# Moving attention matmuls inside layers 4, 6 and 7 of a pipelined audio tower

### What is the reference?

```python
# token mixer, 8 layers
up   = relu(a + shift_r(up)   @ W2.T + b2)
down = relu(a + shift_l(down) @ W2.T + b2)
miu  = relu(c + (shift_r(up) @ W4.T + b4) + (shift_l(down) @ W4.T + b4))
# attention, one step per token
m_next = max(lf + m, li); i_s = exp(li - m_next); f_s = exp(lf + m - m_next)
M = f_s * M + i_s * outer(vt, kt); n = f_s * n + i_s * kt
h = sigmoid(op) * (M @ qt) / max(abs(n . qt), 1e-6)      # then RMS norm, norm_scale
# tower
h = tok(x)
h = h + attn(layernorm(h))
h = h + ffn(layernorm(h))     # 8 experts, softmax weights from the mean over sequences
```

### Which lines change?

In full turns alone (`full`), instructions change places; none is added or taken away.

- Layer 4: the projection p = 4 is issued between the input terms of banks 0 and 1.
- Layer 6: scores (4, 5) are issued at that place; the second half of layer 6 comes behind the second norm's variance matmuls.
- Layer 7: projection 5 is issued between its halves; scores (6, 7) move behind the first input terms of the final sum.
- Final sum: three first parts, then the second parts of bank 0, the last first part, the transposes of the values, both denominators, and the second parts of bank 1.
- ScalarE: relu 6 is split around the second norm's logarithms; its exponentials follow the second half.
- VectorE: the first running maximum comes behind the update of HH.

```diff
--- before.py
+++ after.py
@@ -557,9 +557,9 @@
             nc.scalar.preload_act_table_set(LN_EXP)
             act.wait_ge(cleared, 13)
 
-            def relu(it, k):
-
-                for j in range(4) if k in ON_ACT else (0, 2):
+            def relu(it, k, js=range(4)):
+
+                for j in js if k in ON_ACT else (0, 2):
                     act.wait_ge(s["mix_mm"], 32 * it + 4 * k + j + 1)
                     nc.scalar.activation(U3[:, 2 * j:2 * j + 2, 1:T + 1], rowsof(TB[j][:, :]), ACT.Relu)\
                         .then_inc(s["relu_a"], 1)
@@ -636,6 +636,7 @@
                 gm, ga, gl = (it - G, a - G, l - G) if plain else (it, a, l)
                 last = it == G and not plain
                 last_late = it == G + 1 and not plain
+                full = mix and att and late and not plain
                 if plain:
                     settle(act, it, mix, att, late)
                 if mix:
@@ -741,18 +742,24 @@
                         act.wait_ge(s["m_out"], SB * a + 2 * h + 2)
                         nc.scalar.activation(RS_FS[:, hs(h)], MR[:, hs(h)], ACT.Exp, bias=REF, scale=-1.0)\
                             .then_inc(s["e2_out"], 1)
-                if mix:
-                    relu(it, 6)
+                def second_factor():
+                    for h in range(2):
+                        act.wait_ge(s["rs2_ln"], 2 * l + h + 1)
+                        nc.scalar.activation(RSL[:, hs(h)], RSL[:, hs(h)], ACT.Exp, scale=-0.5)\
+                            .then_inc(s["rs2_out"], 1)
+
+                if mix:
+                    relu(it, 6, range(2) if full else range(4))
                 if it == 1:
                     deviations()
                 if late:
                     for h in range(2):
                         act.wait_ge(s["var2_mm"], 2 * l + h + 1)
                         nc.scalar.activation(RSL[:, hs(h)], QB[2 + h][:, :], ACT.Ln, bias=TOK_EPS).then_inc(s["rs2_ln"], 1)
-                    for h in range(2):
-                        act.wait_ge(s["rs2_ln"], 2 * l + h + 1)
-                        nc.scalar.activation(RSL[:, hs(h)], RSL[:, hs(h)], ACT.Exp, scale=-0.5)\
-                            .then_inc(s["rs2_out"], 1)
+                if full:
+                    relu(it, 6, (2, 3))
+                if late:
+                    second_factor()
                 if last:
                     ahead_h1(4)
                     ahead_h2(3)
@@ -883,6 +890,22 @@
                             bank_sum(it, k, j, late)
                     for j in (2 * p, 2 * p + 1):
                         inputs(k, j, buf, late)
+
+            def first_pair(it, k, buf, late, between=None):
+
+                bank_sum(it, k, 0, late)
+                bank_sum(it, k, 1, late)
+                inputs(k, 0, buf, late)
+                if between:
+                    between()
+                inputs(k, 1, buf, late)
+
+            def second_pair(it, k, buf, late):
+
+                bank_sum(it, k, 2, late)
+                bank_sum(it, k, 3, late)
+                inputs(k, 2, buf, late)
+                inputs(k, 3, buf, late)
 
             def project(a, l, p, late):
 
@@ -970,32 +993,43 @@
                                    AT[:, SB * k + n, T:T + C], start=False, stop=True)
                 mm.then_inc(s["av_mm"], 1)
 
+            def final_inputs(it, p, buf):
+
+                relu_done(pe, it, 7, p)
+                for j in (p, p + 2):
+                    r = j // 2
+                    pe.matmul(TB[p][half[r], :], w_in[D * r:D * r + KC, 1, :],
+                              XB[D * r:D * r + KC, buf, 512 * j:512 * j + 512], start=True, stop=False)
+
+            def part_sum(j, r, late, stop):
+                down = r ^ turned[j, 8, late]
+                return pe.matmul(TB[j % 2][half[j // 2], :], w4T[half[r], :],
+                                 U3[half[r], 2 * j:2 * j + 2, 2 * down:2 * down + T], start=False, stop=stop)
+
+            def first_sums(it, js, late):
+
+                for j in js:
+                    relu_done(pe, it, 7, j)
+                    part_sum(j, j // 2, late, False).then_inc(s["fin_first"], 1)
+
+            def second_sums(it, p, late):
+
+                pe.wait_ge(s["fin_first"], 4 * it + 3 + p)
+                part_sum(p, 1, late, True)
+                part_sum(p + 2, 0, late, True).then_inc(s["fin_mm"], 1)
+
             def final(it, buf, late, between=None, beside=None):
 
 
                 for p in range(2):
-                    relu_done(pe, it, 7, p)
-                    for j in (p, p + 2):
-                        r = j // 2
-                        pe.matmul(TB[p][half[r], :], w_in[D * r:D * r + KC, 1, :],
-                                  XB[D * r:D * r + KC, buf, 512 * j:512 * j + 512], start=True, stop=False)
-
-                def part_sum(j, r, stop):
-                    down = r ^ turned[j, 8, late]
-                    return pe.matmul(TB[j % 2][half[j // 2], :], w4T[half[r], :],
-                                     U3[half[r], 2 * j:2 * j + 2, 2 * down:2 * down + T], start=False, stop=stop)
-
-                for j in range(4):
-                    relu_done(pe, it, 7, j)
-                    part_sum(j, j // 2, False).then_inc(s["fin_first"], 1)
+                    final_inputs(it, p, buf)
+                first_sums(it, range(4), late)
                 if between:
                     between()
-                pe.wait_ge(s["fin_first"], 4 * it + 4)
                 for p in range(2):
                     if beside:
                         beside(p)
-                    part_sum(p, 1, True)
-                    part_sum(p + 2, 0, True).then_inc(s["fin_mm"], 1)
+                    second_sums(it, p, late)
 
             def experts_in(t, banks, done):
                 F = t // EP
@@ -1092,9 +1127,12 @@
                 if last_late:
                     ahead_step(7)
                 if att and not plain:
-                    for p in range(2, 5):
+                    for p in range(2, 4 if full else 5):
                         project(a, l, p, late)
-                if mix:
+                if full:
+                    first_pair(it, 4, buf, late, lambda: project(a, l, 4, late))
+                    second_pair(it, 4, buf, late)
+                elif mix:
                     layer(it, 4, buf, late)
                 if att and not plain:
                     scores(a, (0, 1))
@@ -1111,9 +1149,11 @@
                         center(QB[2 + h], h, hh(gl, h), s["l2c_mm"])
                 if last_late:
                     ahead_in(N_AHEAD - 1)
-                if att and not plain:
+                if att and not plain and not full:
                     scores(a, (4, 5))
-                if mix:
+                if full:
+                    first_pair(it, 6, buf, late, lambda: scores(a, (4, 5)))
+                elif mix:
                     layer(it, 6, buf, late)
                 if late:
                     for h in range(2):
@@ -1122,7 +1162,12 @@
                             mm = pe.matmul(QB[2 + h][half[r ^ h], :], mean_mat[half[r], D * r:D * r + D], SQL[half[r], hs(h)],
                                            start=True, stop=True)
                         mm.then_inc(s["var2_mm"], 1)
-                if att and not plain:
+                if full:
+                    second_pair(it, 6, buf, late)
+                    first_pair(it, 7, buf, late)
+                    project(a, l, 5, late)
+                    second_pair(it, 7, buf, late)
+                elif att and not plain:
                     scores(a, (6, 7))
                     project(a, l, 5, late)
                 if last_late:
@@ -1130,7 +1175,7 @@
                 if last:
                     ahead_step(4)
                     ahead_step(5)
-                if mix:
+                if mix and not full:
                     layer(it, 7, buf, late)
                 def turn_values():
                     for h in range(2):
@@ -1171,7 +1216,18 @@
                             pe.wait_ge(rec, J * REC + 2)
                             pe.matmul(QB[0][:, :], sel, K[:, hs(h)], start=True, stop=True)
                             pe.matmul(QB[1][:, :], sel, Q[:, hs(h)], start=True, stop=True).then_inc(bcast_mm, 1)
-                if mix:
+                if full:
+                    final_inputs(it, 0, buf)
+                    scores(a, (6, 7))
+                    final_inputs(it, 1, buf)
+                    first_sums(it, range(3), late)
+                    second_sums(it, 0, late)
+                    first_sums(it, (3,), late)
+                    turn_values()
+                    denominator(0)
+                    denominator(1)
+                    second_sums(it, 1, late)
+                elif mix:
                     final(it, buf, late, *((turn_values, denominator) if att and not plain else ()))
                 if att and not plain:
                     for n in range(SB):
@@ -1574,7 +1631,8 @@
 
                 if att and not plain:
```

(3 more changed lines are left out.)

### What does the profiler show before the change?

The page is one execution under the profiler, slowest core; times in us unless marked ns, Lnnn a source line. Parts: engine busy times, 40 slices in busy tenths (PEclk is TensorE's granted clock), DMA queues, the critical chain, the costliest instruction groups (busy, mean ns, idle before and its releaser), DMA issues.

```text
span 550.7 us, 11823 instructions
## 1 busy us (share of the span) xinstructions
PE 522.3 (95%) x4698; PEld 236.5 (43%) x4698; DVE 413.0 (75%) x711; ACT 373.6 (68%) x663; POOL 143.3 (26%) x156
## 2 busy tenths in 40 slices
PE   6999999999999999999999999898799999999993
PEld 5534455454454454454454453444333333333330
DVE  6428989957967967966966967996378888866674
ACT  1558779759869859859859858966555455555550
POOL 9400111140160160160160160260032231322120
PEclk8899999999999999999999999999999999999998
DMA  3440000000000000000000000000002121121212
GB/s 64 96 100 2 1 23 1 2 23 2 1 23 1 2 23 2 1 23 2 1 1 2 1 2 1 0 2 2 1 2 39 20 39 30 30 39 21 39 21 43
DMA packets 41145, 10.03 MB, mean 18 GB/s; under 512 B 39669, under 2 KB 39837, under 8 KB 41085
## 3 DMA queue, kind: packets, MB, share of 16 engines
q1 hardware_dynamic: 39941, 8.32, 8.3%
q0 software_dynamic: 768, 0.69, 0.6%
q10 hardware_dynamic: 376, 0.21, 0.2%
HBM read 4.62 MB, written 4.59 MB: 17 GB/s over the span
## 4 chain that ended last, share of the span: by engine, by line
PE 72%; DVE 17%; issue 4%; ACT 4%; DMA 1%; ACTq 0%; DVEq 0%
PE TB L871 12%; PE QB L1248 10%; PE TB L1005 9%; PE TB L1013 5%; PE QB L1013 4%; PE QB L926 4%; PE QB L906 4%; PE TB L985 3%; PE TB L853 3%; PE QB L933 3%; PE QB L950 3%; PE TB L933 2%; DVE U L1360 2%; ACT LF_UT L686 2%; DVE AT L1391 2%
## 5 line engine op out<-in xcount | busy, mean ns | idle before, releaser
L871 PE MATMUL TB<-U,w2T 64*64 64x512 f32 x896 | 144.9, 605 | 0.3 <-ACT U L564 0.3
L564 ACT ACTIVATE U<-TB 128x512 f32<-128x512 f32 x176 | 96.6, 596 | 41.5 <-PE TB L853 41.1
L795 ACT ACTIVATE E<-TB,bn_t 128x512 f32<-128x512 f32 x106 | 67.0, 683 | 63.3 <-PE TB L1005 63.3
L853 PE MATMUL TB<-X,w_in 42*64 42x512 bf16 x512 | 75.7, 386 | 3.7 <-DMA X<-x_parts_by_row 2.2
L1005 PE MATMUL TB<-XN,fw 64*64 64x512 f32 x512 | 69.1, 592 | 1.5 <-ACT E L572 1.5
L871 PEld LDWEIGHTS TB<-U,w2T 64*64 64x64 f32 x896 | 49.4, 135 | 38.3 <-issue 17.9
L1360 DVE TENSOR_SCALAR U<-TB 128x512 f32<-128x512 f32 x80 | 52.4, 683 | 15.6 <-PE TB L853 15.6
L906 PE MATMUL QB<-XC_IS,wproj 64*64 64x512 f32 x384 | 61.8, 604 | 1.5 <-ACT LI L695 1.0
L1248 PE MATMUL QB<-E,fwo 64*64 64x512 f32 x216 | 55.9, 590 | 0.8 <-DVE E L1700 0.8
L1248 PE MATMUL QB<-E,fwo_sw 64*64 64x512 f32 x216 | 55.2, 590 | 0.0
L489 POOL TENSOR_TENSOR RSL<-HR,RSL 128x512 f32<-128x512 f32 x14 | 18.0, 1307 | 132.9 <-ACT RSL L713 132.9
(11 more groups left out here) (260 smaller groups left out, 953.6 us busy)
## 6 DMA issues: line engine op xcount, KB each, us to landing
result<-V SPq DMA_DIRECT2D x64, 64.0 KB, 1.8
X<-x_parts_by_row SPq DMA_DIRECT2D x45, 48.0 KB
XN<-in_ffn_v SPq DMA_DIRECT2D x2, 256.0 KB, 4.6
XN<-in_ffn_g SPq DMA_DIRECT2D x2, 256.0 KB, 7.7
x_parts_by_row<-XN SPq DMA_DIRECT2D x3, 112.0 KB, 2.8
fw<-in_ffn_W POOLq DMA_DIRECT2D x2, 128.0 KB, 4.0
XN<-in_x SPq DMA_DIRECT2D x1, 224.0 KB, 2.7
X<-x_parts_by_row ACTq DMA_DIRECT2D x3, 48.0 KB
```

The source lines that it names most:

```text
L564: nc.scalar.activation(U3[:, 2 * j:2 * j + 2, 1:T + 1], rowsof(TB[j][:, :]), ACT.Relu)\
L795: nc.scalar.activation(H1[(N_AHEAD + i) % 2][:, k, :], TB[k][:, :], ACT.Relu, bias=bn_t[:, 0, p:p + 1]).then_inc(b["h1"], 1)
L853: mm = pe.matmul(TB[j][half[out_half], :], w_in[D * r:D * r + KA, 0, :], XB[D * r:D * r + KA, buf, 512 * j:512 * j + 512], start=(k == 0), ...
L871: pe.matmul(TB[j][half[r ^ (j in SWAPPED[k, late])], :], w2T[half[r], D * r:D * r + D], U3[half[r], 2 * j:2 * j + 2, 2 * down:2 * down + T ...
```

### How fast was the old version?

| | before |
|---|---|
| device time, median of 3 (lowest to highest) | 556.18 us (554.29 to 556.71) |
| the profiled execution's own time | 552.57 us |
| its span in the trace | 550.7 us |
| TensorE (PE) busy | 522.3 us (95%) |
| VectorE (DVE) busy | 413.0 us (75%) |
| ScalarE (ACT) busy | 373.6 us (68%) |
| GpSimd (POOL) busy | 143.3 us (26%) |
| chain that ended last, by engine | PE 72%, DVE 17%, issue 4%, ACT 4% |

### What happened to the run time?

The edit saved 1.3% of the run time.

| | before | changed |
|---|---|---|
| device time, median (lowest to highest) | 556.44 us (554.29 to 559.4, 4 runs) | 549.53 us (549.07 to 550.49, 4 runs) |
| ratio of the two, 95% interval | | 0.9874 (0.9826 to 0.9922) |
| profiled execution: its time, its span | 552.57, 550.7 us | 549.23, 547.5 us |
| TensorE, VectorE, ScalarE busy | 522.3, 413.0, 373.6 us | 520.1, 412.6, 370.7 us |
| one full turn in the trace (four of the six) | 42.08 us | 41.64 us |

What follows compares the result with a forecast made beforehand. TensorE, busy nearly all of each 42.1 us turn, and VectorE's 25.94 of 26.20 us stretch were the bounds. Slack of 1.4 us less V0's 0.8 us delay left 0.6 us a turn, 3.4 us in six: 552.8 us, range 548.0 to 557.5.

Steps and rivals of the forecast that it cites:

- 0.6 us a turn: Full turns: net slack left to win after V0's delay, 3.4 us in six turns.
- the slower way: Turn's end: scores 6 and 7 come 0.8 us later than thought, VectorE idles 1.6 us, V0 passes 240.4; 558 us.
- HH ahead of the running maximum ends TensorE's wait of 0.56 us: Second norm: centering matmuls no longer wait behind the 1.26 us maximum and run closer; about 1.3 us gained on TensorE.
- relu 7 ends 1.1 us sooner: ScalarE, layer 7: first banks already summed, so the 1.02 us wait goes; relu 7 ends about 1.1 us sooner.
- VectorE would idle 0.8 us: Turn's end: scores 6 and 7 move behind layer 7's first relu; VectorE idles about 0.8 us, V0 comes about 239.6.
- 1.4 us of slack: Turn's end: V0's transposes start at 240.17, 1.4 us after V0 was ready; about 0.6 us stays winnable.
- denominators and sums *behind* the transposes: Final sum, behind V0's transposes: denominators and final sums take about as long as before.
- VectorE's unbroken stretch: VectorE, 213.8 to 240.0: busy 25.94 of 26.20 us, the other bound; its work stays the same in all.

Runs made afterwards that it cites:

- a second: The kernel before and the changed kernel, both unaltered, compared again later: 554.22 and 548.49 us, ratio 0.9914 (0.9874 to 0.9954).

### Why the kernel got faster, and where the prediction was right or wrong

The main cause of the measured outcome: each of the six full turns is 0.44 us shorter (41.64 us instead of 42.08), 2.6 us in all. That is the balance of two things that runs took apart. Interleaving layers 6 and 7 with attention and norm matmuls, together with updating HH ahead of the running maximum, wins 1.25 us a turn: with the final sum's order alone put back, a turn takes 40.83 us and the kernel 543.7 us. The new order of the final sum costs 0.8 us a turn: put alone into the kernel before, it takes a turn from 42.08 to 42.86 us. Between the medians lie 6.9 us in the first comparison and 5.7 in a second; at equal mean granted clock it is 2.6 to 2.7 us. The rest goes with the clock in the runs that have it on record: it was at 0.986 or below in 16 of 31 runs of the kernel before and in none of 9 of the changed one. For the first comparison this is not shown, as its runs of the kernel before have no clock on record. Whether the change itself keeps the clock up is open: the kernel with the final sum put back had one run of four at 0.985, and a trace of the changed kernel has a stretch of 12 us at a mean of 0.86 behind the last full turn too.

- The prediction forecast 552.8 us within 548.0 to 557.5, from 0.6 us a turn. The time of 549.53 us lies in that range, and the direction was right; the turns gave 0.44 us. That 0.44 came near 0.6 is in part luck: a gain of 1.25 us, twice the forecast, and a cost of 0.81 us that was not forecast leave it over. The median fell by twice the forecast, which the turns' 2.6 us do not explain; the clock, which the prediction did not hold, goes with the rest where it is on record. (A small slip beside it: the slower way was priced at 0.3 us a turn and 558 us, but 240.4 is 0.2 us behind 240.17, and 558 lies outside the stated range.)
- That HH ahead of the running maximum ends TensorE's wait of 0.56 us, and wins some 1.3 us there, was right: the wait is gone, and the centering matmuls end 1.16 us sooner after the turn's scan (13.37 us instead of 14.53). With the maximum put first again a turn takes 42.22 us, 0.58 us longer. But it is worth this only together with the new layers. With layers 6 and 7 as before and HH still first, a turn takes 42.78 us, hardly better than 42.86 us with the final sum's order alone: TensorE then idles 1.0 us ahead of scores 4 and 5, for banks that VectorE frees no sooner than before (14.24 us after the scan, 14.23 before). The new layers without the new place of HH are worth 0.64 us (42.86 to 42.22).
- That relu 7 ends 1.1 us sooner, because ScalarE's wait of 1.02 us ahead of it goes, was right in kind and mis-sized: the wait is gone, and relu 7 ends 2.0 us sooner, counted from the turn's scan (22.00 us instead of 24.00). Relu 6, the layer ahead of it, already starts 0.65 us sooner (15.99 us instead of 16.64), which the forecast left out.
- That VectorE would idle 0.8 us for scores 6 and 7, and V0 (the values scaled by `lam`, the last thing that VectorE makes ahead of the transposes) come 0.8 us later, was mis-sized too: it idles 0.26 us, and V0 is ready 24.99 us after the scan, 24.96 before.
- With these two sizes right, and nothing else, the forecast would have been larger: 1.4 us of slack between V0 and its transposes, and 1.25 us a turn in the run with the final sum's old order. What took most of it is the step that the prediction left out. It spoke only of the denominators and sums *behind* the transposes taking as long as before (right: 1.87 and 1.88 us) and put at nothing that the second parts of bank 0 now stand *ahead* of them: twelve matmul records in 3.06 us instead of eight in 2.27 before, or in 1.93 with the old order in the changed kernel. V0 is ready 0.9 us before TensorE comes for it.
- Where the 3.06 us come from: three first parts take 1.88 us, because two of them use the same quadrant of the array and follow each other. The second parts add to the same bank and wait until these have landed; TensorE loads no weights for 0.98 us. The last first part, whose quadrant is empty by then, stands behind that wait in the program. From 234.33 on the three matmuls left run side by side and take 1.08 us. So the moved sums do have a neighbour; what costs is that they stand behind a wait for the parts ahead of them. In the old order all four first parts run two and two, in 1.93 us. No run keeps the early sums but puts the last first part ahead of their wait, so what that alone would give back is not shown.
- Why the moved sums don't shorten the part they left: each denominator and each pair of second parts use different quadrants of the array (the denominators map a half to itself, the second parts map each half to the other), so in the old order they ran side by side, and the sums cost nothing there. In the new one the two denominators, which share their quadrants, follow each other and take the same 1.87 us with half of the sums beside them. The Trainium skill's "TensorEngine Tiling (Array Packing)", section "Tile-to-Partition Mapping", ties each of the four 64x64 tiles to one half of the inputs and one half of the outputs, and its "Key Properties" say that tiles operate independently. The trace agrees: eight records of a layer's sums, which fill all four quadrants, take 1.09 us (in the kernel before, from 229.13 us on), and the eight of the final sum's first parts, which use two, take 1.93 us where no relu holds them up.
- That VectorE's unbroken stretch of some 25 us is the other bound was right, but it did not yet bind: TensorE was still 0.9 us behind it. With the final sum put back, V0's transposes start 0.05 us after V0, and VectorE ends last.
- The change to layer 4 is worth nothing: put back, a turn stays at 41.64 us.

### What carries over to other kernels?

Here the sums cost nothing where they ran beside the denominators in free quadrants (1.88 us with all of them, 1.87 with half), and cost 0.8 us a turn where they had to wait for the parts ahead of them. So on both sides of a move, count which quadrants are free and which wait the moved matmuls bring along, and what stands behind that wait in program order. A reorder on one engine can be worth nothing until the other engine's order follows it, so test such parts with the rest of the change in place, and each alone. Judge a periodic kernel by the period in its trace (here within 0.02 us) when the medians of whole runs move by 2 us for the same program (552.25 and 554.39 us).

### What did the runs show of the hardware?

Runs of one and the same program took 550.9 to 556.6 us with a mean granted clock of 0.993 to 0.980. In one trace stretches at half clock (1.2 GHz) came behind the last full turn, where TensorE was busy 9.68 and 9.16 of 12 us; in another trace of the same program the clock stayed up there, with TensorE busy 51.12 of 60 us. Over the first 42.8 us the mean clock was 0.96 in the one and 0.92 in the other. The Trainium skill's "TensorE: Matmul & The Clock Gate", section "What's actually happening", says that the same kernel has different numbers of slow matmuls at its start from run to run; these two means at the start agree with it. That a stretch far behind the start is hit in one run and not in another is told by the traces of this case alone.

Fp32 matmuls of 64x64 tiles in different quadrants ran side by side: eight records over four quadrants took 1.09 us, eight over two quadrants 1.93 us.
